# Where the first network's second normalization is scaled: GpSimd's two passes against two VectorE passes

### Which function is being tuned?

```python
def _L0_gnn_ref(x, adj, attn_w, attn_b, W1, b1, W2, b2, g1, beta1, g2, beta2):
    for l in range(3):
        ...                                        # masked softmax attention -> agg
        h = layernorm(x + agg, g1[l], beta1[l])
        ff = gelu(h @ W1[l] + b1[l]) @ W2[l] + b2[l]
        x = layernorm(h + ff, g2[l], beta2[l])     # (z2 - mean) * rstd * g2 + beta2
    return x

x = _layernorm(x + _L0_gnn_ref(x, adj, ...))       # adds the input, then the next three networks
...
```

### What does the change do?

VectorE computes x itself in two passes of scalar_tensor_tensor over the four graphs: `scaled` makes (z2 - mean) * g2, and `stored` multiplies by rstd and adds beta2. In the last layer `stored` adds `xin` in place of beta2, after GpSimd's `prepare` has added beta2 to `xin`. `norm2_end`, `gain2` and `enter` go; the two passes stand after `gelu_low(t, 4)` in every step, and GpSimd's `gain1` comes right after the second root in every step.

```diff
-            def gain2(s, l):
-                ...
-                eng.tensor_tensor(out=xs[:, slot, :, :], in0=z2[:, :, :], in1=wide(g2b, l), op=ALU.mult)
-                ...
-                eng.tensor_tensor(out=xs[:, slot, :, :], in0=xs[:, slot, :, :], in1=wide(beta2b, l), op=ALU.add)
-            def enter(s, b):
-                ...
-                    eng.tensor_tensor(out=xs[:, slot, :, :], in0=xs[:, slot, :, :], in1=xin[:, b, :, :], op=ALU.add)
+            def prepare(s, b):
+                if there(s):
+                    eng.wait_ge(x2_in[b], 16 * ((s - LAST) // 2 + 1))
+                    eng.tensor_tensor(out=xin[:, b, :, :], in0=xin[:, b, :, :], in1=wide(beta2b, L - 1), op=ALU.add)
+                       .then_inc(xin_ready, 1)
...
                 mask_scores(t + 2)
-                if ends:
-                    enter(t - 2, own)
+                if isinstance(t, int) and t >= LAST:
+                    prepare(t, own)
                 if there(t - 1):
                     root(var2_ready, rstd2_ready, ve2, rstd2, t - 1)
+                if there(t + 1):
+                    gain1(t + 1, layer(t + 1), 1 - own)
                 if ends:
-                    if there(t - 1):
-                        gain2(t - 1, layer(t - 1))
-                    if there(t + 1):
-                        gain1(t + 1, layer(t + 1), 1 - own)
                     root3(t - 2)
-                else:
-                    if there(t + 1):
-                        gain1(t + 1, layer(t + 1), 1 - own)
-                    if there(t - 1):
-                        gain2(t - 1, layer(t - 1))
...
-            def norm2_end(t):
+            def scaled(t):
                 if there(t):
+                    l, slot = layer(t), slot_of(t)
+                    for g in range(G):
+                        ins = eng.scalar_tensor_tensor(out=xs[:, slot, g, :], in0=z2[:, g, :], scalar=mv2[:, g, 0:1],
+                                                       in1=g2b[:, l, :], op0=ALU.subtract, op1=ALU.mult)
+                    ins.then_inc(x_chain, 1)
+            def stored(t):
+                if there(t):
                     eng.wait_ge(rstd2_ready, t + 1)
-                    for g in range(G):
-                        ins = eng.tensor_scalar(z2[:, g, :], z2[:, g, :], mv2[:, g, 0:1], rstd2[:, g:g + 1],
-                                                ALU.subtract, ALU.mult)
-                    ins.then_inc(z2_ready, 1)
+                    eng.wait_ge(x_chain, t + 1)
+                    if isinstance(t, int) and t >= LAST:
+                        eng.wait_ge(xin_ready, t - LAST + 1)
+                    for g in range(G):
+                        ins = eng.scalar_tensor_tensor(out=xs[:, slot, g, :], in0=xs[:, slot, g, :],
+                                                       scalar=rstd2[:, g:g + 1],
+                                                       in1=xin[:, t % 2, g, :] if isinstance(t, int) and t >= LAST
+                                                       else beta2b[:, l, :], op0=ALU.mult, op1=ALU.add)
+                    ins.then_inc(x_stored, 1)
...
-                if ends:
-                    norm2_end(t - 1)
                 gelu_low(t, 3)
                 if fronts:
                     first_cols(t, 0)
                 gelu_low(t, 4)
                 if fronts:
                     first_cols(t, 1)
+                scaled(t - 1)
+                stored(t - 1)
                 if ends:
                     moments3(t - 2)
-                else:
-                    norm2_end(t - 1)
                 if not isinstance(t, int) or t >= 0:
                     head_low(t + 1, 1 - own)
                 gelu_low(t, 5)
```

More of the change, by code:

```diff
@@ L245, in networks @@
         rstd2_ready = sem("rstd2_ready")
-        z2_ready = sem("z2_ready")
         x_chain = sem("x_chain")
         x_stored = sem("x_stored")
-        entered = sem("entered")
+        xin_ready = sem("xin_ready")
         ln3_chain = sem("ln3_chain")
@@ L421, in load_x_again @@
             def load_x_again(g):
-                eng.wait_ge(entered, g - 1)
+                eng.wait_ge(x_stored, LAST + g - 1)
                 eng.dma_start(xin[:, g % 2, :, :], x[g].rearrange("g n d -> n g d")).then_inc(x2_in[g % 2], 16)
@@ L499, in gain1 @@
                    .then_inc(hb_ready, 1)
-            def gain2(s, l):
[L503 to L509, removed]
-            def enter(s, b):
-                if there(s):
[L514 to L518, removed]
+            def prepare(s, b):
+                if there(s):
+                    eng.wait_ge(x2_in[b], 16 * ((s - LAST) // 2 + 1))
+                    eng.tensor_tensor(out=xin[:, b, :, :], in0=xin[:, b, :, :], in1=wide(beta2b, L - 1), op=ALU.add)\
+                       .then_inc(xin_ready, 1)
             def root3(s):
@@ L646, in _ @@
                 step(t, t % 2, masks=t <= NG - NG_FIRST, piece=t - 2 if 2 <= t < PIECES + 2 else None)
-            two_by_two(eng, step, NG - NG_FIRST + 2, LAST + 2)
-            for t in range(LAST + 2, STEPS - 1):
-                step(t, t % 2, ends=True)
+            two_by_two(eng, step, NG - NG_FIRST + 2, LAST)
+            for t in range(LAST, STEPS - 1):
+                step(t, t % 2, ends=t >= LAST + 2)
                 if t == LAST + 2:
@@ L654, in _ @@
                     name_labels((t - LABEL_STEP + 1) // 2, (t - LABEL_STEP + 1) // 2)
-            enter(STEPS - 3, 1)
+            prepare(STEPS - 1, 1)
             root(var2_ready, rstd2_ready, ve2, rstd2, STEPS - 2)
@@ L658, in _ @@
             root3(STEPS - 3)
-            gain2(STEPS - 2, L - 1)
             outer_root(n2, 0)
@@ L1452, in moments3 @@
                     slot = slot_of(s)
-                    eng.wait_ge(entered, n + 1)
+                    eng.wait_ge(x_stored, s + 1)
                     wait(eng, drop3_ready, n)
@@ L1743, in _ @@
                 step(t, t % 2)
-            two_by_two(eng, step, 6, LAST + 2)
-            for t in range(LAST + 2, STEPS):
+            two_by_two(eng, step, 6, LAST)
+            for t in range(LAST, STEPS):
                 set_up(t)
@@ L1748, in _ @@
                     eng.wait_ge(war_done, 1)
-                step(t, t % 2, ends=True)
+                step(t, t % 2, ends=t >= LAST + 2)
             gelu_low(STEPS - 1, KH - 1)
             first_front()
-            norm2_end(STEPS - 1)
+            scaled(STEPS - 1)
+            stored(STEPS - 1)
             moments3(STEPS - 2)
```

### Where does the old version spend its time?

The page is one execution under the profiler, slowest core; times in us unless marked ns, Lnnn a source line. Parts: engine busy times, 40 slices in busy tenths (PEclk is TensorE's granted clock), DMA queues, the critical chain, the costliest instruction groups (busy, mean ns, idle before and its releaser), DMA issues.

```text
span 1757.0 us, 34833 instructions
## 1 busy us (share of the span) xinstructions
PE 1633.0 (93%) x10748; PEld 1185.7 (67%) x10748; DVE 1500.2 (85%) x4559; ACT 1272.1 (72%) x2753; POOL 947.8 (54%) x746
## 2 busy tenths in 40 slices
PE   2999999999999999999999998997879999999895
PEld 2677666777776767767676666665566777777773
DVE  4788888898889888898889899898778999989973
ACT  2878887877777777877777777784647777777674
POOL 3366666654555545554566675775454545445332
PEclk8999999999999999999999999998989999999997
DMA  8200100010000000000100000000100011011001
GB/s 284 84 26 30 37 25 6 6 36 0 0 0 0 0 0 0 0 0 0 45 13 26 13 25 18 20 26 12 37 13 1 19 37 37 19 37 32 18 25 36
DMA packets 49751, 45.90 MB, mean 26 GB/s; under 512 B 2433, under 2 KB 48177, under 8 KB 49649
## 3 DMA queue, kind: packets, MB, share of 16 engines
q1 hardware_dynamic: 48384, 41.87, 7.9%
q0 software_dynamic: 400, 1.97, 0.3%
q10 hardware_dynamic: 864, 0.81, 0.2%
HBM read 36.25 MB, written 8.39 MB: 25 GB/s over the span
## 4 chain that ended last, share of the span: by engine, by line
PE 56%; DVE 16%; ACT 14%; issue 6%; POOL 5%; SPq 1%; DVEq 1%; DMA 0%; ACTq 0%; POOLq 0%
PE bank L1015 20%; PE bank L1028 18%; DVE junk L1353 4%; PE bank L1089 3%; PE bank L1125 3%; ACT bank L755 2%; ACT gt L753 2%; PE bank L975 2%; DVE z L1397 2%; PE bank L1003 2%; PE bank L1079 2%; POOL xin L625 2%; DVE gt L1416 2%; PE bank L1099 2%; DVE aw L1499 1%
## 5 line engine op out<-in xcount | busy, mean ns | idle before, releaser
L1028 PE MATMUL bank<-w2h,gt 128*128 (+1 forms) x3072 | 566.5, 273 | 0.0
L1015 PE MATMUL bank<-ht,w1h 128*128 128x512 f16 x1536 | 462.0, 383 | 39.9 <-DVE gt L1416 39.0
L753 ACT ACTIVATE gt<-bank,b1c 128x512 f16<-128x512 f32 x384 | 263.6, 687 | 254.2 <-PE bank L1015 252.4
L1028 PE MATMUL bank<-w2l,gt 128*128 (+1 forms) x1536 | 419.3, 273 | 0.0
L1028 PEld LDWEIGHTS bank<-w2h,gt 128*128 128x128 f16 x3072 | 300.9, 98 | 55.4
L1416 DVE TENSOR_TENSOR gt<-bank,gt 128x512 f16<-128x512 f32 x384 | 259.6, 685 | 91.1 <-ACT bank L755 91.0
L478 POOL TENSOR_TENSOR rstd<-ve,half 128x4 f32<-128x4 f32 x96 | 100.5, 1047 | 388.2 <-DVE ve L1387 312.2
L1015 PE MATMUL bank<-ht,w1l 128*128 128x512 f16 x768 | 294.1, 383 | 0.0
L755 ACT ACTIVATE bank<-bank,b1c 128x512 f32<-128x512 f32 x384 | 252.9, 659 | 0.0
L1015 PEld LDWEIGHTS bank<-ht,w1h 128*128 (+1 forms) x1536 | 146.7, 98 | 153.3 <-DVE gt L1416 31.8
L1028 PEld LDWEIGHTS bank<-w2l,gt 128*128 128x128 f16 x1536 | 150.3, 98 | 43.6 <-issue 0.3
(11 more groups left out here) (202 smaller groups left out, 3415.4 us busy)
## 6 DMA issues: line engine op xcount, KB each, us to landing
xs<-in_x SPq DMA_DIRECT2D x16, 512.0 KB, 4.7
xin<-in_x SPq DMA_DIRECT2D x16, 512.0 KB, 3.9
out<-xin SPq DMA_DIRECT2D x16, 512.0 KB, 3.2
adji<-in_adj SPq DMA_DIRECT2D x28, 256.0 KB, 3.7
xin<-in_L_gnn_W SPq DMA_DIRECT2D x8, 512.0 KB, 4.0
gt<-in_L_gnn_W SPq DMA_DIRECT2D x2, 1024.0 KB, 10.9
z<-in_adj SPq DMA_DIRECT2D x4, 256.0 KB, 10.4
aw<-in_L_gnn_attn_w ACTq DMA_DIRECT2D x1, 512.0 KB, 7.7
```

Of the source, the lines that this page charges most:

```text
L753: eng.activation(gt[:, 0, m, :], hid[HID[m]][:, :], ACT.Gelu, scale=1.0 / WS, bias=b1c[:, l, m:m + 1]).then_inc(gh_done, 1)
L1015: ins = eng.matmul(hid[HID[m]][:, :], w[:, l, k, m * 128:(m + 1) * 128], ht[own][:, a, k, :], start=(n == 0), stop=(n == 3 * KD - 1))
L1028: ins = eng.matmul(pair(ff, g), gt[:, a, k, g * N:(g + 1) * N], w[:, l, k, :], start=(k == 0 and a == 0 and w is w2h and g % 2 == 0), stop ...
```

### How fast was the old version?

| | |
|---|---|
| median of 3 runs | 1754.77 us (1753.91 to 1755.98) |
| the profiled execution | 1759.19 us, its span 1757.0 us |
| TensorE (PE) busy | 1633.0 us (93%) |
| VectorE (DVE) busy | 1500.2 us (85%) |
| ScalarE (ACT) busy | 1272.1 us (72%) |
| GpSimd (POOL) busy | 947.8 us (54%) |
| mean granted clock | 0.978 |

### Did it help?

The kernel now needs 2.0% more time.

The changed kernel takes 1790.9 us (median of 4 runs, 1787.93 to 1791.96) against 1754.34 us of the kernel before on the same chip. The ratio is 1.0205, with a 95% interval of 1.0187 to 1.0222: slower by 36.6 us, outside the forecast range.

The account below looks back on a forecast made before the run. It took TensorE as the first network's bound, held up by VectorE once a step. About 0 in loop steps, +13 us in the last layer and -8 us at the end gave +5 us: 1760 us, between 1742 and 1774.

Parts of the forecast that it names:

- The stall itself: Last layer's steps: `gain1` moves onto VectorE's first pass, bringing in 2.8 us of stall a step.
- The step that failed: Last layer: VectorE's work grows by 2.6 us a step, 1.2 us reaching the end, in 11 steps: +13 us.
- The halving: Last layer: half of VectorE's 2.6 us growth taken as reaching the end, because TensorE already waits 1.69 us for it.
- The loop steps: Loop steps: the second pass adds about 1.4 us, VectorE's idle time lies right behind it; about 0 expected.
- The gain at the end: Last steps and start of the other networks: GpSimd's missing passes help, -8 us.
- Four label comparisons: Last steps: the comparisons that took 6.89 us should lose some 3 us, part of the -8 us.
- The other side: Last layer costs nothing as first-pass stall shrinks or hides, dot product's 1.6 us return: about 1735 us; faster had 0.29.
- 11 times 1.6 us: Last layer: the dot product's stall of about 1.6 us, beside `gain1` before, goes in 11 steps.

### Why was the prediction wrong?

The main cause of the 36.6 us is that GpSimd's `gain1` (gain and offset of the first normalization, two instructions of 2.35 and 2.41 us) and VectorE's first pass (`scaled`) now run at the same time in the last layer, and that the first pass then stands still until `gain1` is over: four instructions take 4.57 us there, and 1.67 us when `gain1` is made to wait until both passes are done. With that one wait added, the changed kernel took 1728.99 us, 26 us faster than the kernel before. With nothing but `gain1` moved ahead in the last layer of the old kernel, and no second pass, it took 1781.19 us, 26 us slower. The second VectorE pass is not what costs.

Point by point:

- **The stall itself was foreseen.** The prediction read from the loop steps that a normalization beside `gain1` loses 2.8 us, and said that in the last layer the first pass would lose this. It lost 2.9 us (4.57 against 1.67). On the mechanism, the "SBUF — State Buffer" page of the Trainium skill ("Who interferes with whom") says that a VectorE instruction with two SBUF inputs contends with a GpSimd instruction that reads SBUF, and that whichever starts second is blocked until the other ends. The traces agree: the longest of the 192 instructions of the first pass took 2603 ns, and with `gain1` out of the way the longest took 480.
- **The step that failed is what the stall is worth.** The prediction let VectorE's work grow by 2.6 us in each of 11 steps of the last layer and took half of it as reaching the end (as 1.2 us; half of 2.6 is 1.3): +13 us. The stretch from step 32 to step 45 grew by 35.8 us. Nearly all of VectorE's delay reached the end: in the 13 steps from step 33 to step 46 its busy time grew by 37.5 us (319.89 to 357.35) and the stretch by 35.1 (352.59 to 387.73). The halving leaned on a wait of TensorE of 1.69 us, and that was another wait, for the first bank read of the next step. The passes and `moments3` stand in front of `head_low`, VectorE's read of the banks with the next group's input, and of one more bank read; for these two the next step's up-projections and TensorE's extra products at the end of a step wait. TensorE stood there 3.3 to 3.9 us at the end of 8 of the 13 steps. Behind 7 of these waits the granted clock of some 4 us was 0.50 to 0.78, behind one it stayed 1.00. Of the 35.1 us, 19.2 went to more idle time and 15.9 to the same products at a lower mean clock (0.94, 0.98 before). The delay of VectorE was passed on almost whole, not halved.
- **The loop steps were right, the steps ahead of them were missed.** The prediction expected about 0 there; steps 5 to 31 grew by 0.9 us in all, as the second pass fits into VectorE's idle time. Steps 1 to 4 grew by 10.3 us. At the end of steps 0 to 3 TensorE makes the columns of the later layers' shifts, behind `head_low`, and in steps 1 to 3 it now waited 0.93 to 0.97 us for that; the step that the rows were read from has no such work. With `gain1` after the passes these 10.3 us were gone.
- **The gain at the end was there.** The prediction put 8 us on the last steps and the start of the other networks. From step 46 to the other networks' third group the profiles show 6.5 us (108.6 before, 102.1 changed). Another 8.0 us lie behind, in work that the change does not touch, and are not counted. Four label comparisons fell from 6.97 to 4.53 us, less than the 3 us assumed.
- **The other side, as the prediction told it, was half true.** It named a case in which the stall hides and the last layer gives something back, and put it at about 1735 us (its own terms, 11 times 1.6 us and 8 us, give 1729). The stall did not hide by itself. Without the collision steps 32 to 45 took 12.6 us less than before: the gain was in the change, and the place of `gain1` on GpSimd hid it.

Putting the passes behind `head_low` and the next bank read, with `gain1` where the change has it, made it 1832.23 us, though the first pass took 1.66 us there: the place in front of `head_low` is one in which VectorE otherwise waits for ScalarE, 4.49 us in one loop step. What costs in the changed kernel is the length of the first pass in that place, not that it stands there.

### What carries over to other kernels?

When work is taken off GpSimd, look at what GpSimd does earlier because of it: an instruction that moves up may land on VectorE instructions that then stand still until it ends, counted as busy time (here a scalar_tensor_tensor of two SBUF tiles took 2.57 us in place of 0.47, and four tensor_scalar of one tile each 5.42 in place of 1.37). An order on the idle engine, here one semaphore wait, can turn a loss into a gain, but only where what it waits for comes early: with the same wait and the passes moved behind `head_low` and a bank read, the kernel took 2019.89 us. And before halving a delay because an engine has some idle time, find out which wait of TensorE ends last behind it, in every kind of step, as a wait of a few microseconds may be followed by products at half the clock (0.50 and 0.51 in three of the stretches here).

### What did the runs show of the hardware?

The length of a TensorE wait was not the only thing that went with a fall of its clock. At the end of a step in the changed kernel's early part TensorE waited only 0.96 us, then made 16 products of one column each, and the granted clock from 124 to 129 us was 0.59 (timeline and windows view):

```profile
123.67 2.44 PE L973 MATMUL bank<-beta1c,xin 128*128 128x1 f32 x16 [0.96 <-DVE ht L1389]
```
```profile
119.00:124.00 5.00, 4.04 (x30) 2.72 (x27) 4.90 (x10) 4.97 (x10) 0.47 (x1) 1.00 0.00 0
124.00:129.00 5.00, 5.00 (x29) 3.98 (x29) 4.17 (x19) 0.48 (x1) 0.00 (x0) 0.59 0.01 3
129.00:134.00 5.00, 5.00 (x23) 3.35 (x22) 1.88 (x8) 2.50 (x4) 3.23 (x2) 0.73 0.11 9
```

The two steps beside it had the same products behind waits of 0.93 and 0.97 us, and 0.66 in the 5 us from 97 and from 154. In the last layer a wait of 3.30 us, up to 959.59 us, was followed by no fall: the granted clock was 1.00 from 958 to 970. In the kernel before, the same early steps made the same narrow products without an idle row of TensorE, and the granted clock from 100 to 172 us was 1.00. That is part of how so small a wait cost those steps up to 4.4 us each.
